# Order of the first loads and the first units of a gated recurrence on eight cores

### What does this kernel compute?

```python
comb = jnp.concatenate([x_t, h], axis=-1)
z = jax.nn.sigmoid(comb @ Wz + bz)
r = jax.nn.sigmoid(comb @ Wr + br)
comb2 = jnp.concatenate([x_t, r * h], axis=-1)
h_cand = jnp.tanh(comb2 @ Wh + bh)
h_new = (1.0 - z) * h + z * h_cand
h_next = jnp.where(prop, jnp.tanh(h_new @ Wp + bp), h_new)   # prop: each 4th step
...
return x + ys
```

### Which lines change?

The first gate's weights are loaded in three pieces (column 0, column 1, columns 2 and 3), with the halves of x between them. The late half of x is rounded in two pieces, one on VectorE and one on ScalarE, where ScalarE had rounded the whole of it. The eight units of gate R are done in the order EARLY 0, EARLY 1, LATE 0, LATE 1, EARLY 2, LATE 2, EARLY 3, LATE 3, where they were four EARLY and then four LATE. The numbers of matmuls and of bytes are the same.

```diff
-        w_first_loaded = [sem(f"w_first_loaded{m}") for m in range(2)]
+        w_first_loaded = [sem(f"w_first_loaded{j}") for j in range(3)]
...
-        x_hi_ready, x_lo_ready = [sem(f"x_hi_ready{j}") for j in range(OWN_PARTS + 1)], sem("x_lo_ready")
+        x_hi_ready, x_lo_ready = [sem(f"x_hi_ready{j}") for j in range(2 * OWN_PARTS)], sem("x_lo_ready")
...
-        X_PIECES = [(EARLY, slice(*HALVES[0])), (EARLY, slice(*HALVES[1])), (LATE, slice(0, KT))]
+        X_PIECES = [(part, slice(*half)) for part in (EARLY, LATE) for half in HALVES]
 
         def x_piece(part, k):
 
-            return k // HALF if part == EARLY else len(X_PIECES) - 1
-
-        UNITS = [(g, part, m) for g, part in ((R, EARLY), (R, LATE), (Z, EARLY), (C, EARLY), (Z, LATE), (C, LATE)) for m in range(KT)]
+            return part * len(HALVES) + k // HALF
+
+        UNITS = [(R, EARLY, 0), (R, EARLY, 1), (R, LATE, 0), (R, LATE, 1), (R, EARLY, 2), (R, LATE, 2), (R, EARLY, 3), (R, LATE, 3)]
+        UNITS += [(g, part, m) for g, part in ((Z, EARLY), (C, EARLY), (Z, LATE), (C, LATE)) for m in range(KT)]
...
-            for part, some in enumerate((slice(0, 1), slice(1, KT))):
-                sp.dma_start(staged(0)[:, some], w_in[:, 0, some]).then_inc(w_first_loaded[part], 16)
-                sp.dma_start(x_own[:, part], x_own_in[:, part]).then_inc(x_own_loaded[part], 16)
+            for j, some in enumerate((slice(0, 1), slice(1, 2), slice(2, KT))):
+                sp.dma_start(staged(0)[:, some], w_in[:, 0, some]).then_inc(w_first_loaded[j], 16)
+                if j < OWN_PARTS:
+                    sp.dma_start(x_own[:, j], x_own_in[:, j]).then_inc(x_own_loaded[j], 16)
...
@@ scalar engine
             split_first(0)
             split_x(1)
-            for m in range(1, KT):
-                split_first(m)
+            split_first(1)
             act.wait_ge(bias_ready, 2)
             keep(0)
-            split_x(2)
+            split_x(3)
+            split_first(2)
+            split_first(3)
...
@@ vector engine
-            for m in range(1, KT):
-                split_first(m)
+            split_first(1)
+            round_x(2)
+            split_x(2)
+            split_x(3)
             dve.wait_ge(bias_ready, 2)
             for u in range(1, len(UNITS), 2):
...
                 keep(u)
                 if u == 1:
-                    split_x(2)
+                    split_first(2)
+                    split_first(3)
```

More of the change, by code:

```diff
@@ L478, in split_first @@
             def split_first(m):
-                act.wait_ge(w_first_loaded[min(m, 1)], 16)
+                act.wait_ge(w_first_loaded[min(m, 2)], 16)
                 nc.scalar.activation(w_hi[:, 0, m], staged(0)[:, m], ACT.Copy, scale=W_SCALE).then_inc(w_hi_ready, 1)
@@ L597, in split_first @@
             def split_first(m):
-                dve.wait_ge(w_first_loaded[min(m, 1)], 16)
+                dve.wait_ge(w_first_loaded[min(m, 2)], 16)
                 dve.wait_ge(w_hi_ready, m + 1)
```

### What did one profiled run look like?

The page is one execution under the profiler, slowest core; times in us unless marked ns, Lnnn a source line. Parts: engine busy times, 40 slices in busy tenths (PEclk is TensorE's granted clock), DMA queues, the critical chain, the costliest instruction groups (busy, mean ns, idle before and its releaser), DMA issues.

```text
span 235.6 us, 13427 instructions; the slowest of 8 cores (230.0 to 235.6 us)
## 1 busy us (share of the span) xinstructions
PE 216.7 (92%) x6025; PEld 205.4 (87%) x6025; DVE 175.4 (74%) x420; ACT 149.6 (64%) x383; POOL 31.9 (14%) x47
## 2 busy tenths in 40 slices
PE   2489999999999999999999999999999999898993
PEld 0258888899988999999999999999999999898992
DVE  0466779738777787776667859999679997789975
ACT  3167285678878778795787557566466665475651
POOL 0010020002422223330000000000120333033210
PEclk9999999999999999999999999999999999999999
DMA  6999989400000000000000000000000000200010
GB/s 134 279 335 294 300 226 108 77 1 6 3 6 3 6 4 3 6 4 6 3 6 3 7 3 6 3 6 3 7 3 7 3 6 3 97 3 3 6 72 25
DMA packets 2793, 12.20 MB, mean 52 GB/s; under 512 B 560, under 2 KB 688, under 8 KB 1968
## 3 DMA queue, kind: packets, MB, share of 16 engines
q1 hardware_dynamic: 2016, 9.56, 12.7%
q0 software_dynamic: 576, 1.77, 5.3%
q10 hardware_dynamic: 144, 0.01, 0.0%
HBM read 12.04 MB, written 1.06 MB: 56 GB/s over the span
## 4 chain that ended last, share of the span: by engine, by line
PE 74%; DVE 10%; ACT 6%; DMA 4%; issue 4%; SPq 0%; DVEq 0%
PE own_bank L909 29%; PE past_bank L909 25%; PE spare L909 5%; PE own_bank L1021 5%; PE own_bank L1024 5%; PE own_bank L1027 5%; DMA ring<-w_in 4%; DVE peaks L653 2%; DVE h_hi L687 1%; DVE taken L679 1%; DVE rh_hi L663 1%; DVE past_kept L749 1%; ACT past_bank L442 1%; ACT cand L428 1%; ACT own_bank L473 1%
## 5 line engine op out<-in xcount | busy, mean ns | idle before, releaser
L909 PE MATMUL own_bank<-h_hi,w_store 128*128 128x65 f16 x1312 | 48.8, 193 | 2.3 <-DVE h_hi L687 1.5
L909 PE MATMUL past_bank<-past_x,w_store 128*128 128x64 f16 (+1 forms) x1248 | 49.1, 194 | 0.1
L909 PEld LDWEIGHTS own_bank<-h_hi,w_store 128*128 128x128 f16 x1312 | 43.6, 97 | 3.4 <-issue 3.2
L909 PEld LDWEIGHTS past_bank<-past_x,w_store 128*128 128x128 f16 x1248 | 42.2, 98 | 0.2 <-issue 0.2
L909 PE MATMUL past_bank<-past_h,w_store 128*128 128x64 f16 x896 | 34.8, 194 | 0.8 <-DVE past_h L611 0.4
L473 ACT ACTIVATE own_bank<-x_sums 128x260 f32<-128x260 f32 x84 | 32.5, 392 | 2.9 <-DVE x_sums L605 0.9
L909 PEld LDWEIGHTS past_bank<-past_h,w_store 128*128 128x128 f16 x896 | 30.0, 98 | 1.0 <-issue 1.0
L909 PE MATMUL own_bank<-rh_hi,w_store 128*128 128x65 f16 x720 | 26.8, 193 | 2.2 <-issue 1.2
L909 PEld LDWEIGHTS own_bank<-rh_hi,w_store 128*128 128x128 f16 x720 | 23.9, 97 | 2.8 <-issue 2.8
L1021 PE MATMUL own_bank<-x_parts,w_store 128*128 128x272 f16 x96 | 16.4, 298 | 7.0 <-DVE x_parts L632 6.3
L442 ACT ACTIVATE past_bank<-past_bias_seed 128x256 f32<-128x256 f32 x53 | 20.5, 387 | 1.7
(11 more groups left out here) (103 smaller groups left out, 354.4 us busy)
## 6 DMA issues: line engine op xcount, KB each, us to landing
ring<-w_in SPq DMA_DIRECT2D x6, 1024.0 KB, 15.4
past_x<-x_past_in POOLq DMA_DIRECT2D x4, 432.0 KB, 9.0
x_own<-x_own_in SPq DMA_DIRECT2D x2, 544.0 KB, 8.9
ring<-w_in SPq DMA_DIRECT2D x1, 768.0 KB, 10.0
out<-y SPq DMA_DIRECT2D x1, 520.0 KB, 3.6
out<-y SPq DMA_DIRECT2D x1, 390.0 KB, 2.5
ring<-w_in SPq DMA_DIRECT2D x1, 256.0 KB, 3.5
out<-y SPq DMA_DIRECT2D x1, 130.0 KB, 1.7
```

Source lines behind the costliest of these rows:

```text
L909: return nc.tensor.matmul(dst, weights, v, start=False, stop=True, skip_group_check=True)
```

### How fast was the old version?

| What | Value |
|---|---|
| time, median of 3 runs | 237.77 us (236.09 to 237.94) |
| time of the profiled execution | 237.37 us |
| its span, slowest core (core 4) | 235.6 us |
| spans of cores 0 to 7 | 231.5, 230.0, 232.7, 230.0, 235.6, 230.2, 230.7, 233.0 us |
| mean granted TensorE clock of the cores | 0.995 to 1.000 |
| PE busy | 216.7 us, 92% of the span |
| DVE busy | 175.4 us, 74% |
| ACT busy | 149.6 us, 64% |

### What happened to the run time?

The kernel needs nearly the same time, 0.39% less.

| | Kernel before | Kernel changed |
|---|---|---|
| time, median of 20 executions each | 237.21 us | 236.16 us |
| ratio of the times, 95% interval | | 0.9961 (0.9942 to 0.998) |
| profiled execution: its time, its span | 237.37 us, 235.6 us | 236.75 us, 234.9 us |
| spans of cores 0 to 7 in it | see above | 231.3, 234.3, 233.3, 233.8, 230.5, 234.9, 232.8, 233.1 us |
| PE busy on the slowest core | 216.7 us | 215.5 us |

The change makes the kernel 0.4% faster, about 0.9 us (the medians differ by 1.05 us).

A forecast was written before the change was run, and what follows sets the result against it. It took PE on slowest core 4 as the unbroken chain from 12.39 to 51 us. The 0.76 us pause plus 1.6 us of clock gave 2.4 us there; 1.7 us came off the slowest of eight: 236.1 us, range 234.5 to 237.5 us.

The forecast's parts named there:

- The 0.76 us pause goes away: Core 4, ahead of the second unit: column 1 in its own piece lands earlier, removing PE's 0.76 us pause.
- Core 4 reaches full clock at 14.6 us instead of 17.80 us: Core 4, first units: without the pause PE gets full clock earlier, worth another 1.6 us, 2.4 us in all.
- the clock term: Core 4, first units: less PE work at half rate because full clock comes earlier, worth 1.6 us.
- The core that sets the end gains less than core 4: Slowest of eight cores: core 7, at 233.0 us, gains little, so 1.7 us is taken off.
- Two units at half rate give time to round the late half ahead of the third unit: Ahead of the third unit: two slow units cover the late half's rounding, 0.44 us and twice 0.68 us on DVE.
- A late rounding stops PE and keeps the clock low: Ahead of the third unit: PE pauses about 1 us, the clock stays low for 5.4 us, ending at about 239.5 us.

The follow-up runs named there:

- Zero products: The kernel before with 30 more products of zeros on PE ahead of the first unit, pieces and order as before; ratio 0.997 (0.9937 to 1.0003).

### Why was the prediction right in its range, and where its sum was off?

The main cause of the gain is that column 1 of the first gate's weights no longer waits for a 768 KB transfer. The pause ahead of the second unit was 0.46 and 0.64 us in the mean of eight cores in two profiles of the kernel before, and nil in two of the changed one. With only that transfer cut in two, the mean of the eight spans fell by 0.50 +- 0.11 us. With columns 1 to 3 loaded in one piece again, and the new order and rounding kept, the kernel took 1.0006 of the time before (0.9972 to 1.0041). With the pause lengthened by 1.65 us, the mean rose by 2.27 us and the ratio was 1.0088.

- *The 0.76 us pause goes away.* Right. It was 0.76 us on the core that the forecast read, and 0.55 us in the mean of sixteen cores.
- *Core 4 reaches full clock at 14.6 us instead of 17.80 us, worth another 1.6 us, so 2.4 us with the pause.* This is the step that was mis-sized, in two ways. The sum counts the pause twice: the 3.2 us between these two times hold the 0.76 us pause, so only 2.4 us of them are work at half rate, worth 1.2 us, and the sum is 2.0 us. The worst core took 10.5 and 10.7 us from its first to its fifth unit before, and 8.3 us in both profiles of the changed kernel, which is 2.2 to 2.5 us. And the term holds for such a core alone. The mean core gained 0.78 us there, 0.55 us of it the pause, so at most about 0.2 us is left for the clock, and that is less than the 0.4 us by which the two profiles of the changed kernel differ. Groups of four at half rate were 4.5 per core before and 4.4 after.
- *Why the clock term vanished in the mean.* In three profiles of kernels that load columns 1 to 3 in one piece (24 cores) the four cores with a pause of over 0.7 us had 7 to 9 such groups, the sixteen with 0.17 to 0.69 us had 3 to 5, 3.4 in the mean, and four had no pause and 4 to 6. Without the pause they are 3 to 6 on all cores, 4.4 in the mean. The worst cores gained, and those with a short pause had nothing to gain.
- *The core that sets the end gains less than core 4, so 1.7 us.* The direction was right and the size too large: 0.92 us for the mean of the slowest spans (234.18 to 233.26 us when the two kernels were timed again), against 0.90 us for the mean of all cores. The forecast took one execution's slowest core, in which a pause and nine half-rate groups met, for the rule. In 33 executions of before, the slowest core stands 1.84 us above the mean, and with the change 1.74 us; the spread doesn't come from the pause.
- *Two units at half rate give time to round the late half ahead of the third unit.* Right on 15 of 16 cores; one, already at full rate in its second unit, waited 0.28 us.
- *A late rounding stops PE and keeps the clock low, 239.5 us.* It did not happen. Half of its mechanism is real, though: with a pause longer by 1.65 us at the second unit, half-rate groups rose from 4.5 to 6.8 per core.
- *Left out:* a wait of 0.23 to 0.58 us at the ninth unit, on 6 of 16 cores. It and smaller delays there give back about 0.2 us in the mean.

The predicted 236.1 us lies beside the measured 236.16 us partly by luck, as two errors cancel: 1.7 us was taken off a base of 237.77 us, and about 0.9 us came off a base of 237.21 us.

What stays open: the profiles account for 0.56 us up to the ninth unit, while the mean of the spans fell by 0.90 +- 0.13 us. Two executions of one kernel differ by 1.4 us behind the ninth unit, mostly in waits that the profile gives no releaser for ("issue": 0.9 and 1.8 us of PE in the mean of the cores), so the remaining 0.3 us can't be placed. Nor can it be said whether the order and the two-engine rounding add something to the small piece: the piece alone brought 0.50 +- 0.11 us and the whole change 0.90 +- 0.13 us, but each beside its own executions of the kernel before, whose means lie 1.0 us apart (233.39 and 232.37 us).

The page "TensorE: Matmul & The Clock Gate" of the Trainium skill, section "Part 1: The HAM clock gate (the "warmup" mystery)", says that "the default state is throttled, and activity releases the throttle", and that the same kernel changes its rate after a different number of matmuls from run to run. The trace agrees on both: the first group of every core runs at half rate in the kernels before and after, and the kernel before shows 3 to 9 such groups. The same section puts the penalty under 1% of a typical kernel's span. Here 4.5 groups at 0.44 us extra are 2.0 us, or 0.9% of the span, in the mean; on the core with nine they are 4.0 us, or 1.7% of 235.6 us, and there the measurement is above the page's figure.

### What carries over to other kernels?

Let the size of a first transfer be what the next piece of work needs, and no more: cutting one 768 KB load so that its first 256 KB land alone was enough to take a wait of 0.5 us in the mean off the cores. Such a wait at the head of a stretch without a break reached the end of the kernel: made 1.65 us longer, it cost 2.27 us. When the time is that of the slowest of many cores, read the pause, the start and the clock of all of them, in two executions if they are to be had, before a term read from the slowest core is put into the sum. When an engine is made to run ahead, look at what it will meet next; here it was the landing of the next weights, and the order of two jobs on DVE that made the sums wait for them.

### What did the runs show of the hardware that was not expected?

- On one core the clock fell after work had begun again, and not in the idle time. Zero products had brought PE to full rate; it idled for 2.70 us, began its first unit at 9.47 us at full rate, and the granted clock read 1.00 from 10 to 11 us (PE busy 1.00), 0.57 from 11 to 12 us (0.65) and 0.50 from 12 to 13 us.
- In the first half-rate stretch of the kernels before and after, the granted clock's column reads 1.00, though matmuls of 272 columns follow each other at 0.227 us there and at 0.116 us later. Only the later fall showed up in the column.
- The time at which the early half of x can be used differs by 2.5 us between the cores of one execution (first unit at 7.00 to 9.51 us in the first profile of the kernel before), although all cores issue the same transfers.
